# The inverse inside a chunked delta rule, regrouped into stages over two halves of the tiles

**Trace summary.** The page is one execution under the profiler, slowest core; times in us unless marked ns, Lnnn a source line. Parts: engine busy times, 40 slices in busy tenths (PEclk is TensorE's granted clock), DMA queues, the critical chain, the costliest instruction groups (busy, mean ns, idle before and its releaser), DMA issues. The chain is left out here.

```text
span 331.1 us, 8010 instructions; the slowest of 8 cores (328.1 to 331.1 us)
## 1 busy us (share of the span) xinstructions
PE 277.0 (84%) x3238; PEld 216.5 (65%) x3238; DVE 195.8 (59%) x505; ACT 150.2 (45%) x307; POOL 98.9 (30%) x146
## 2 busy tenths in 40 slices
PE   5899999999859877799998778997998966872892
PEld 5767667766544566698844566985887856761842
DVE  5397667721258996366578984666779510133634
ACT  2778667665325477452443884532245321201120
POOL 6811647661023564011025560111142200000201
PEclk9999999999998867778888868888685795555797
DMA  4778751000002200000013000000000000000001
GB/s 109 202 186 217 182 170 64 2 3 2 0 1 65 48 0 3 1 2 2 0 31 81 3 2 0 2 2 0 2 2 2 0 4 4 6 4 2 1 2 32
DMA packets 11157, 11.91 MB, mean 36 GB/s; under 512 B 4976, under 2 KB 7920, under 8 KB 11120
## 3 DMA queue, kind: packets, MB, share of 16 engines
q1 hardware_dynamic: 10832, 11.13, 13.0%
q10 hardware_dynamic: 288, 0.26, 0.3%
HBM read 8.77 MB, written 0.26 MB: 27 GB/s over the span
## 5 line engine op out<-in xcount | busy, mean ns | idle before, releaser
L622 DVE TENSOR_REDUCE a_negm<-ps 128x2 f32<-128x1024 f32 x32 | 38.0, 1220 | 14.0 <-PE ps L327 13.8
L508 ACT ACTIVATE a_prob<-ps 128x512 f32<-128x512 f32 x64 | 34.1, 604 | 9.2 <-PE ps L349 9.2
L194 PE MATMUL ps<-ident 128*128 128x128 f32 x166 | 27.7, 330 | 9.7 <-DMA ident<-in_ident 4.1
L194 PEld LDWEIGHTS ps<-ident 128*128 128x128 f32 x166 | 26.3, 243 | 11.1 <-issue 5.3
L349 PE MATMUL ps<-a_qx,a_kz 128*128 128x256 f32 x128 | 25.5, 305 | 1.9 <-ACT a_prob L508 1.5
L1036 ACT ACTIVATE b_prob<-ps,b_low_scaled,b_root 128x128 f32<-128x128 f32 x64 | 23.3, 481 | 6.3 <-DVE b_low_scaled L1186 6.3
L349 PEld LDWEIGHTS ps<-a_qx,a_kz 128*128 128x128 f32 x128 | 19.8, 189 | 7.0 <-ACT a_prob L508 4.0
L1117 POOL TENSOR_TENSOR b_rot<-b_rot,b_swap 128x1024 f32<-128x1024 f32 x8 | 18.9, 2362 | 17.3 <-DVE b_swap L1167 17.3
L327 PE MATMUL ps<-a_kz,a_qg 128*128 128x512 f32 x64 | 22.1, 426 | 0.5 <-DVE a_kz L652 0.4
L355 PE MATMUL ps<-a_prob,a_va 128*32 128x256 f32 x256 | 17.9, 385 | 0.0
L791 PE MATMUL ps<-b_wqkv,b_h_in 128*128 128x512 f32 x32 | 17.3, 680 | 0.0
(11 more groups left out here) (367 smaller groups left out, 663.2 us busy)
## 6 DMA issues: line engine op xcount, KB each, us to landing
b_past<-b_v SPq DMA_DIRECT2D x14, 128.0 KB, 2.3
b_wqkv<-in_b_wqkv SPq DMA_DIRECT2D x2, 768.0 KB, 8.4
c_w_taps<-in_c_taps SPq DMA_DIRECT2D x1, 768.0 KB, 4.4
b_w<-in_b_w SPq DMA_DIRECT2D x2, 341.0 KB, 7.2
b_wo<-in_b_wo SPq DMA_DIRECT2D x2, 256.0 KB, 7.1
b_direct<-in_b_direct SPq DMA_DIRECT2D x2, 256.0 KB, 7.2
b_swap<-in_b_swap SPq DMA_DIRECT2D x2, 256.0 KB, 7.3
a_kz<-a_kg SPq DMA_DIRECT2D x8, 64.0 KB, 2.0
```

The source lines that it names most:

```text
L194: pe.matmul(m.ps[:, bank, at:at + P], m.ident[:], m.ident[:], start=True, stop=True)
L508: act.activation(prob[:, q % 3, j, :], ps[:, EX + exp_item(e) % 3, :], ACT.Exp).then_inc(s.act_served, 1)
L622: dve.tensor_reduce(negm[:, g, qt, j:j + 2], ps[:, bank:bank + 2, :], AX.X, ALU.max, negate=True).then_inc(s.dve_served, 1)
```

**Timings so far.**

| what | before |
|---|---|
| device time, median of 3 runs | 333.5 us (332.96 to 334.08) |
| device time of the profiled execution | 333.13 us |
| its span on the slowest core (core 5) | 331.1 us |
| spans of the 8 cores | 328.1 to 331.1 us |
| mean granted TensorE clock of the 8 cores | 0.813 to 0.823 |
| PE (TensorE matmul) busy | 277.0 us, 84% |
| PEld (TensorE weight load) busy | 216.5 us, 65% |
| DVE (VectorE) busy | 195.8 us, 59% |
| ACT (ScalarE) busy | 150.2 us, 45% |
| POOL (GpSimd) busy | 98.9 us, 30% |

**Task.**

```python
A = -(kb @ jnp.swapaxes(k, -1, -2)) * strict_lower      # 32 x 32 for each chunk and head
for i in range(1, chunk):
    A = A.at[..., i, :i].add(jnp.einsum('...j,...jc->...c', A[..., i, :i], A[..., :i, :i]))
T = A + jnp.eye(chunk, dtype=A.dtype)                   # = (I - A0)^-1
u = T @ v
w = T @ kb
def step(S, xs):
    qi, ki, ui, wi, g = xs
    attn = qi @ jnp.swapaxes(ki, -1, -2) * tril_inc
    u_t = ui - wi @ S
    o_i = qi @ S + attn @ u_t
    S_new = g[..., None, None] * S + jnp.einsum('bhck,bhcv->bhkv', ki, u_t)
    return (S_new, o_i)
```

**Patch.** M itself is no longer made, only its transpose, for a half of the tiles (two tiles) at a time, and M squared isn't either. The stages are `turned` (M's transpose), `solve` (X), `add_first` (X + MX, added in place in PSUM), `multiply` (Y = M times that) and `add_second` (MY added in place). Each stage but the last runs for both halves before the first `across`; `add_second` of half 0 does too, and that of half 1 is put between the scan steps of tile 0, one head after each. Every product sits on a diagonal part of the array (32 rows, the same 32 columns). Both versions have 320 products in the inverse and stream the same number of columns. The diff, cut to its core:

```diff
-    VALUES, XT, COL, MIX, KQ, GRAM, UW, TURNED, STATE, OUT = (1, 0), 6, 6, 7, 4, 2, (4, 5), 6, 7, 0
+    VALUES, XT, COL, MIX, KQ, GRAM, UW, TURNED, AGAIN, STATE, OUT = (1, 0), 6, 6, 7, 4, 2, (4, 5), (6, 1), (2, 3), 7, 0
...
-    by_part = lambda bank: ps[:, bank, :].rearrange("p (a h c) -> p a h c", a=4, c=32)
-    turned_at = lambda: ps[:, TURNED, 0:P].rearrange("p (h c) -> p h c", c=32)
+    of_half = lambda bank, n: ps[:, bank, 0:8 * n].rearrange("p (t h c) -> p t h c", t=2, c=n)
+    turned_at, x_at, y_at = (lambda h: of_half(TURNED[h], 32)), (lambda h: of_half(UW[h], 64)), (lambda h: of_half(AGAIN[h], 64))
+    systems = lambda which=range(H2): [(t, head, c) for head in which for t in range(2) for c in range(4)]
+    flat = lambda a: a.rearrange("p t h c -> p (t h c)")
...
-            def first_round(t):
-                if t == 0:
+            def turned(h):
+                if h == 0:
                     pe.wait_ge(s.tt_done, 1)
                     pe.wait_ge(s.below_zeroed, 1)
                     pe.wait_ge(s.below_made, 3)
-                    pe.wait_ge(s.k_weighed, 1)
                     pe.wait_ge(s.g_copied, 1)
-                if t < 2:
-                    pe.wait_ge(s.v_weighed, t + 1)
-                else:
-                    pe.wait_ge(s.uw_copied, t - 1)
-                if t:
-                    pe.wait_ge(s.second_copied, t)
-                for head in range(H2):
-                    e = H2 * t + head
-                    for c in range(4):
-                        pe.matmul(by_part(UW[t % 2])[rows(c), 0:3, head, :], TT_of(c, e), nvk[rows(c), e, :, :],
-                                  start=head == 0, stop=True, tile_position=(32 * c, 32 * c), skip_group_check=True)
-                for head in range(H2):
-                    e = H2 * t + head
-                    for c in range(4):
-                        last = pe.matmul(turned_at()[rows(c), head, :], nvk[rows(c), e, 0, :], TT_of(c, e),
-                                         start=head == 0, stop=True, tile_position=(32 * c, 32 * c),
-                                         skip_group_check=True)
-                last.then_inc(s.first_made, 1)
-            def second_round(t):
-                pe.wait_ge(s.first_copied, t + 1)
-                pe.wait_ge(s.m_copied, t + 1)
-                for head in range(H2):
-                    for c in range(4):
-                        own = rows(c)
-                        pe.matmul(by_part(UW[t % 2])[own, 1:3, head, :], m_turned[own, t % 2, head, :],
-                                  first[own, t % 2, 1:3, head, :], start=False, stop=True,
-                                  tile_position=(32 * c, 32 * c), skip_group_check=True)
-                for head in range(H2):
-                    for c in range(4):
-                        own = rows(c)
-                        last = pe.matmul(by_part(UW[t % 2])[own, 3, head, :], first[own, t % 2, 0, head, :],
-                                         m_turned[own, t % 2, head, :], start=False, stop=True,
-                                         tile_position=(32 * c, 32 * c), skip_group_check=True)
-                last.then_inc(s.second_made, 1)
-            def third_round(t):
-                pe.wait_ge(s.second_copied, t + 1)
-                for head in range(H2):
-                    for c in range(4):
-                        own = rows(c)
-                        last = pe.matmul(by_part(UW[t % 2])[own, 1:3, head, :], second[own, t % 2, 2, head, :],
-                                         second[own, t % 2, 0:2, head, :], start=False, stop=True,
-                                         tile_position=(32 * c, 32 * c), skip_group_check=True)
-                last.then_inc(s.uw_made, 1)
+                for t, head, c in systems():
+                    e = H2 * (2 * h + t) + head
+                    last = pe.matmul(turned_at(h)[rows(c), t, head, :], nvk[rows(c), e, 0, :], TT_of(c, e),
+                                     start=t == 0 and head == 0, stop=True, tile_position=(32 * c, 32 * c),
+                                     skip_group_check=True)
+                last.then_inc(s.m_made, 1)
+            def solve(h):
+                pe.wait_ge(s.k_weighed, 1)
+                pe.wait_ge(s.v_weighed, 2)
+                for t, head, c in systems():
+                    e = H2 * (2 * h + t) + head
+                    last = pe.matmul(x_at(h)[rows(c), t, head, :], TT_of(c, e),
+                                     nvk[rows(c), e, 1:3, :].rearrange("p a c -> p (a c)"), start=t == 0 and head == 0,
+                                     stop=True, tile_position=(32 * c, 32 * c), skip_group_check=True)
+                last.then_inc(s.x_made, 1)
+            def product(to, h, of, begin, which=range(H2)):
+                for t, head, c in systems(which):
+                    last = pe.matmul(to(h)[rows(c), t, head, :], m_turned[rows(c), h, t, head, :],
+                                     of[rows(c), h, t, head, :], start=begin and t == 0 and head == 0, stop=True,
+                                     tile_position=(32 * c, 32 * c), skip_group_check=True)
+                return last
+            def add_first(h):
+                pe.wait_ge(s.x_copied, h + 1)
+                pe.wait_ge(s.m_copied, h + 1)
+                product(x_at, h, x_part, False).then_inc(s.x_made, 1)
+            def multiply(h):
+                pe.wait_ge(s.x_copied, 2 + h + 1)
+                if h == 0:
+                    pe.wait_ge(s.att_copied, 1)
+                product(y_at, h, x_part, True).then_inc(s.y_made, 1)
+            def add_second(h, which=range(H2)):
+                pe.wait_ge(s.y_copied, h + 1)
+                last = product(x_at, h, y_part, False, which)
+                if H2 - 1 in which:
+                    last.then_inc(s.x_made, 1)
...
-                    pe.wait_ge(s.uw_copied, t + 1)
+                    pe.wait_ge(s.uw_copied, t // 2 + 1)
                     if t == 0:
                         pe.wait_ge(s.att_done, 1)
                     if t == 1:
-                        pe.wait_ge(s.att_copied, 1)
+                        pe.wait_ge(s.y_copied, 2)
...
             keep_warm(m, pe, IDLE, WARM_T)
-            first_round(0)
-            second_round(0)
-            first_round(1)
-            third_round(0)
-            second_round(1)
+            for stage in (turned, solve, add_first, multiply):
+                for part in range(2):
+                    stage(part)
+            add_second(0)
             for c in range(4):
                 across(0, c)
-            third_round(1)
             for t in range(NT):
                 steps = [n for n in range(4 * t, 4 * t + 4) if 1 <= n <= NCH - 2]
@@ -1708,8 +1705,8 @@
                         across(t + 1, i)
                     else:
                         within(i)
-                    if t + 2 < NT and i < 3:
-                        (first_round, second_round, third_round)[i](t + 2)
+                    if t == 0:
+                        add_second(1, (i,))
...
-            def copy_uw(t):
-                act.wait_ge(s.uw_made, t + 1)
-                act.activation(uw[:, 4 * t:4 * t + 4, :, :].rearrange("p h a c -> p a h c"),
-                               by_part(UW[t % 2])[:, 1:3, :, :], ACT.Copy).then_inc(s.uw_copied, 1)
-            def copy_first(t):
-                act.wait_ge(s.first_made, t + 1)
-                act.activation(first[:, t % 2, :, :, :].rearrange("p a h c -> p (a h c)"), ps[:, UW[t % 2], 0:3 * P],
-                               ACT.Copy).then_inc(s.first_copied, 1)
-            def copy_turned(t):
-                act.wait_ge(s.first_made, t + 1)
-                act.activation(m_turned[:, t % 2, :, :], turned_at(), ACT.Copy).then_inc(s.m_copied, 1)
-            def copy_second(t):
-                act.wait_ge(s.second_made, t + 1)
-                act.activation(second[:, t % 2, :, :, :].rearrange("p a h c -> p (a h c)"), ps[:, UW[t % 2], P:4 * P],
-                               ACT.Copy).then_inc(s.second_copied, 1)
+            def copy_x(h, stage):
+                act.wait_ge(s.x_made, 2 * stage + h + 1)
+                act.activation(flat(x_part[:, h, :, :, :]), ps[:, UW[h], :], ACT.Copy).then_inc(s.x_copied, 1)
+            def copy_y(h):
+                act.wait_ge(s.y_made, h + 1)
+                act.activation(flat(y_part[:, h, :, :, :]), ps[:, AGAIN[h], :], ACT.Copy).then_inc(s.y_copied, 1)
+            def copy_uw(h):
+                act.wait_ge(s.x_made, 4 + h + 1)
+                act.activation(uw[:, 8 * h:8 * h + 8, :, :].rearrange("p e a c -> p (e a c)"), ps[:, UW[h], :],
+                               ACT.Copy).then_inc(s.uw_copied, 1)
...
-            copy_first(0)
-            copy_second(0)
-            copy_first(1)
-            copy_uw(0)
-            copy_second(1)
-            copy_uw(1)
-            for t in range(2, NT):
-                copy_first(t)
-                copy_turned(t)
```

(35 more changed lines are left out.)

**Estimate beforehand.** The prediction took TensorE's program in order to set the end from the inverse to the scan's end. Saving 9.1 us and adding 7.7 us leaves 1.4 us saved, 333.5 to 332.1 us, range 329.3 to 334.9, faster at 0.52.

**Effect.** Faster: a run takes 0.7% less time than it did.

The changed kernel takes 331.38 us (median of 9 runs, 330.39 to 333.12), the kernel before beside it 333.55 us. The ratio is 0.993, with a 95% interval of 0.991 to 0.9949: 1.7 to 3.0 us faster. Ratios here compare fast runs alone, without those in which the cores of one die ran longer at a lower clock; medians are of all runs, so a ratio can differ from that of the medians beside it.

The account below looks back on a forecast made before the run.

Parts of the forecast that it names:

- What leaves the scan: Among the scan steps: tile 0 saves 4.4 us and tile 1 4.7 us, 9.1 us in all.
- The 5.2 us: Tile 0 after the change: 64 records of the last addition stay, 26 ns each, some hidden behind steps; about 5.2 us.
- What is added ahead: Ahead of the first cross products: 288 more records plus waits for instructions, so the first scan step comes 7.7 us later.
- the extra waits for instructions: Ahead of the scan: three more waits of 1.0 to 1.5 us, less 1.8 us already paid, and one more; 2.9 us.
- The other term: Ahead of the first cross products: 576 records in place of 288, the 288 more at 16.7 ns costing 4.8 us.
- That instructions come in blocks: TensorE's instructions arrive in blocks of about 128 records, no faster than one in 3.8 us, 30 ns a record.
- The danger named, a clock of 0.50 in the dense stages: Waits break the dense stages; half of the 576 records take 26 ns, not 16.7: 334.8 us; slower had chance 0.22.
- That what follows the scan is unchanged: Behind the scan: the forecast took the rest of the kernel to stay as it was, no time gained or lost.
- The reason given: Work moves from between the scan steps, clock 0.50, to ahead of them, clock 1.00; product count and columns stay.

**Why the prediction was right.**

The forecast of 332.1 us, faster, has the right sign, and 331.4 us were measured. Its terms, one by one:

- **The main cause of the measured gain** is that the later tiles' part of the inverse no longer stands among the scan steps, at a granted clock of 0.50 and behind waits for copies, and that the new form, in pairs of halves, lets it stand ahead of them with hardly a wait for a copy. From the first reading of cross products to the end of the scan the kernel went from 27.5 to 18.0 us; the stretch ahead grew from 11.1 to 17.2 us; 3.4 us are left. On the slowest cores TensorE, with as many records, was busy for 2.0 us less and idle for 1.3 us less. It takes both. With the old three rounds moved ahead of the scan, the two stretches together took 37.2 us, with the new form left among the scan steps 37.0 us, against 38.6 us before and 35.2 us after the change (one trace each; a second trace of the kernel before had 37.7 us and of the changed one 35.6 us).
- **What leaves the scan** was forecast as 9.1 us (tile 0 from 9.6 to 5.2 us, tile 1 from 8.0 to 3.3). In the slowest core's trace it was 9.9 us (4.3 and 3.4, from one reading of cross products to the next): right for tile 1, and 0.9 us too little for tile 0. The 5.2 us don't follow from their own terms: 3.3 us of steps and 64 records of 26 ns are 5.0 us with nothing hidden. Nor were the records hidden: nearly half of the chain of waits through tile 0 is the last addition. What the forecast overlooked is that tile 0 has three scan steps and not four; a step takes some 0.65 us, so 3.3 - 0.65 + 1.7 = 4.3 us.
- **What is added ahead** was forecast as 7.7 us and measured 6.5 us (10.1 to 16.6). Here a term was mis-sized: I took 2.9 us for the extra waits for instructions. The stops grew from 2.05 us (0.23 and 1.82) to 3.79 us, by 1.7 us. The other term, 4.8 us for 288 more records at 16.7 ns, came out at 4.9 us, and that is luck: up to the first scan product there were 256 more (641 and 385), as the old kernel had 32 of its third round there too, and at a clock of 0.81 in place of 1.00 each of the 641 took 17.8 ns.
- **That instructions come in blocks** of some 128 records, one in 3.8 us, was right in kind, and nearly in size: 127 or 128 records from stop to stop in the changed kernel, and 3.5, 3.4 and 3.9 us. Each stop ended 1.2 to 1.5 us after a packet of 16 KB had landed in the instruction queue. Made twice, M's transpose cost 4.0 us in place of the 2.0 us of its own work, and with half the columns in most of the products the stretch was no shorter.
- **The danger named, a clock of 0.50 in the dense stages**, was priced at 2.7 us. It didn't come: the clock stayed at 0.81 or above there in the changed kernel's first trace, and fell to 0.50 once the scan had begun. It would have cost little where the blocks set the pace: with M's transpose made twice, a block at a mean clock of 0.58 took 3.86 us and the next at 0.81 took 4.03 us.
- **That what follows the scan is unchanged** missed in the profiled pair: on the slowest core the last feed-forward part took 11.07 us, from its first normalised tile to its last statistics, where it had taken 9.47, at a clock of 0.81 rather than 1.00. Four of the eight cores of the changed kernel were so and none of the kernel before; on another chip no core was, with 9.48 us before and 9.70 us after in the mean. What brings that clock was not found. By my sum the saving was too small by 2.0 us, and the time of this pair came nearer to it because 1.6 us of the 3.4 were lost there: that is luck too.
- **The reason given was too narrow.** I put the gain down to the place of the work alone. With the old form moved ahead the time was 332.87 us beside 333.65 us, a ratio of 0.9996 (0.9965 to 1.0027): no gain shown. Its stretch ahead took 19.4 us, with four waits for copies of 2.55 us in place of one of 0.71 us, and a clock that fell to 0.50 in its second half. How those two share the 2.2 us was not separated.

**What to carry to other kernels.**

Work placed among the steps of a serial chain isn't hidden once it is longer than the gaps: compare a stretch of steps with and without it in the same trace, here 9.6 and 8.0 us against 3.3, and count the steps in each: the 9.6 us hold three, the others four. When it is moved ahead into a dense stage, bring two independent halves, so that each copy runs behind the other half's products. And when an engine runs many small products, count records from stop to stop, and look for a packet of instructions that lands shortly before each stop ends: where both hold, instructions are the price. As long as a block's products take less time than the block takes to come, here 3.2 to 4.0 us, only fewer instructions help, not fewer columns or a faster clock.

**What the runs showed of the hardware.**

TensorE stopped after every 127 or 128 records of small products (some 256 instructions), 3.2 to 4.0 us from stop to stop over all cores, in every kernel that ran them at 15 to 18 ns a record ahead of the scan. In all eight traces such stops ended 1.2 to 1.6 us after a packet of 16,384 bytes had landed in the instruction queue; in the changed kernel the next packet mostly started 1.0 to 1.2 us after a stop had ended. A stop comes 4.8 us after the one before it where the packet starts later, as in the kernel before (2.3 us).

As long as the blocks set the pace, the granted clock had next to no effect: the stretch ahead of the scan took 17.5 us at 0.98, 17.2 us at 0.86 and, with half the columns, 17.5 us at 0.66 (means of 8 cores). A granted clock of 0.81 appears besides 1.00 (2.4 GHz) and 0.50 (1.2 GHz), for whole stretches, on some cores and in some traces of the same kernel; it made the last feed-forward part 11.07 us instead of 9.48.
